# Three attentions in one kernel: order of the maxima phases, projections into the sum banks by halves of the channels

### What does this kernel compute?

```python
x = x + L0_xattn(layernorm(x), ctx, mask0, ...)     # a transformer layer, see below
x = x + L0_ffn(layernorm(x), weight, bias)          # clip to +-448, round x and weight to FP8 e4m3, product, bias
x = x + L1_xattn(layernorm(x), ctx, ctx, mask1, ...)  # the third attention, 16 heads of 16, masked
x = x + L1_ffn(layernorm(x), ...)                   # router, softmax, the best 2 of 8 experts

def L0_xattn(h, ctx, mask, ...):
    h = post_norm(mha(h, ctx, mask) @ co_w + co_b + h)   # the first attention: 77 keys
    h = post_norm(mha(h, h, None) @ so_w + so_b + h)     # the second attention: 256 keys
    return post_norm(gelu(h @ fi_w + fi_b) @ fo_w + fo_b + h)

def mha(x, ctx, mask):                              # 16 heads of 16 channels
    scores = q @ k.T / 4 + mask
    return softmax(scores) @ v
```

### What does the change do?

The list of phases is ordered anew in all three attentions. In the third attention the second half of the queries (`qs` 1) is selected between the second and the third maxima phase and copied by ScalarE, no longer by VectorE. In the first and third attention the maxima are transposed two groups at a time, by two `mt` phases in place of four. The copies of the values become a phase of their own (`v_copy`), and the products of the values are split by key tiles. The preparation of the FP8 weights (`w8_setup`) is cut in four pieces, and its second piece's steps stand earlier. The residual products become phases of their own (`resid`) and, with the output projection, write to `obank`; the projection goes by halves of the channels, for both halves of the tokens in turn. Several counts of dummy products are lower.

```diff
-             2: [("q", a), ("qs", a, 0), ("qs", a, 1)]}[a]
-    values = [("vproj", a, s) for s in STREAMS] if a < 2 else []
+             2: [("q", a), ("qs", a, 0)]}[a]
+    values = [[("vproj", a, s, t) for t in range(ATT[a]["kt"])] for s in STREAMS] if a < 2 else [[], []]
+    copied = [("v_copy", a)] if a < 2 else []
...
-    if ctx:
-        scores = maxima(0) + split(0) + maxima(1) + split(1) + values + maxima(2) + split(2) + mt(0) + ex(0, 0) + mt(1) + maxima(3) + split(3)
-        scores += ex(0, 1) + mt(2) + ex(1, 0) + mt(3) + ([("b_split",)] if a == 2 else []) + ex(1, 1) + pv(0, 0, 1)
-        scores += [("o_t", a, 0)] + pv(1, 0, 1) + [("ot", a, 0)]
+    if a == 0:
+        scores = maxima(0) + split(0) + maxima(1) + split(1) + maxima(2) + split(2) + values[0] + maxima(3) + split(3) + values[1] + mt(1)
+        scores += ex(0, 0, 1) + copied + mt(3) + ex(1, 0, 1) + pv(0, 0, 1)
+        scores += [("o_t", a, 0)] + pv(1, 0, 1) + [("ot", a, 0)]
+    elif ctx:
+        scores = maxima(0) + split(0) + maxima(1) + split(1) + [("qs", a, 1)] + maxima(2) + split(2) + mt(1) + ex(0, 0) + maxima(3) + split(3)
+        scores += ex(0, 1) + mt(3) + ex(1, 0) + [("b_split",)] + ex(1, 1) + pv(0, 0, 1)
+        scores += [("o_t", a, 0)] + pv(1, 0, 1) + [("ot", a, 0)]
     else:
-        scores = maxima(1) + values[:1] + maxima(3) + split(1) + maxima(4) + mt(0) + ex(0, 0) + values[1:] + maxima(6) + split(2)
-        scores += mt(1) + ex(1, 0) + maxima(5) + ex(0, 1) + maxima(7) + split(3) + mt(2) + ex(1, 1) + pv(0, 0) + ex(2, 0) + pv(0, 1)
-        scores += pv(1, 0) + mt(3) + ex(3, 0) + [("w8_setup", 0)] + pv(1, 1) + [("o_t", a, 0)] + ex(2, 1) + ex(3, 1) + pv(2, 0, 1)
-        scores += [("ot", a, 0), ("w8_setup", 1)] + pv(3, 0, 1)
-    return stack + scores + [("o_t", a, 1), ("ot", a, 1), ("ao_t", a), ("oproj", a)]
+        scores = maxima(1) + values[0] + maxima(3) + split(1) + maxima(4) + mt(0) + values[1][:1] + ex(0, 0) + values[1][1:] + maxima(6) + split(2)
+        scores += mt(1) + maxima(5) + ex(1, 0) + copied + ex(0, 1) + mt(2) + maxima(7) + split(3) + [("w8_setup", 0)] + ex(1, 1)
+        scores += pv(0, 0) + ex(2, 0) + pv(0, 1) + pv(1, 0) + ex(3, 0) + pv(1, 1) + mt(3) + [("w8_setup", 1), ("o_t", a, 0), ("w8_setup", 2)]
+        scores += ex(2, 1) + ex(3, 1) + [("ot", a, 0)] + pv(2, 0, 1) + pv(3, 0, 1)
+    return stack + scores + [("o_t", a, 1), ("resid", a, 0), ("ot", a, 1), ("resid", a, 1), ("ao_t", a), ("oproj", a)]
...
-        return ["dve"] if ph[1:] in ((0, 0), (2, 1)) or ph[1:] == (1, 0) and s == 0 else ["act"]
+        return ["dve"] if ph[1:] == (0, 0) or ph[1:] == (1, 0) and s == 0 else ["act"]
...
 def on_scalar(a, g):
-    return g == 0 or a == 1 and g < 3
+    return g < 2 or a == 1 and g < 3
+
+def turned_with(a, g):
+    return (g - 1, g) if ATT[a]["ctx"] else (g,)
...
-    ('z_t', 0): (24, 0), ('q', 0): (4, 0), ('mx', 0, 0): (0, 1), ('mt', 0, 0): (2, 0), ('mt', 0, 3): (1, 0),
-    ('ot', 0, 1): (2, 0),
-    ('ao_t', 0): (4, 0), ('z_t', 1): (13, 0), ('k', 1): (8, 0), 
-    ('ot', 1, 1): (4, 0), ('ao_t', 1): (5, 0), ('z_t', 2): (13, 0), ('ffn1', 0): (7, 0),
+    ('z_t', 0): (24, 0), ('q', 0): (4, 0), ('mx', 0, 0): (0, 1), ('mt', 0, 3): (1, 0),
+    ('ot', 0, 1): (0, 0),
+    ('ao_t', 0): (1, 0), ('z_t', 1): (13, 0), ('k', 1): (8, 0), 
+    ('ot', 1, 1): (1, 0), ('ao_t', 1): (2, 0), ('z_t', 2): (13, 0), ('ffn1', 0): (7, 0),
...
-    ('mt', 2, 0): (2, 0), ('mt', 2, 3): (1, 0), ('ot', 2, 0): (1, 0),
-    ('ot', 2, 1): (3, 0), ('ao_t', 2): (5, 0), ('z_t', 6): (13, 0), ('router',): (1, 0),
+    ('mt', 2, 3): (2, 0), ('ot', 2, 0): (1, 0),
+    ('ot', 2, 1): (0, 0), ('ao_t', 2): (2, 0), ('z_t', 6): (13, 0), ('router',): (1, 0),
...
                 elif ph == ("w8_setup", 1):
                     setup(v.tensor_copy(small, f8))
+                elif ph == ("w8_setup", 2):
                     setup(v.tensor_scalar(mag, raw8, FP8_MAX, -FP8_MAX, ALU.min, ALU.max))
                     setup(v.tensor_scalar(large, mag, 0.5, None, ALU.mult))
                     setup(v.tensor_copy(f8, large, saturate=False))
                     setup(v.tensor_copy(large, f8))
-                elif ph == ("w8_setup", 2):
+                elif ph == ("w8_setup", 3):
...
+                elif name == "resid":
+                    a, s = ph[1:]
...
+                    mm(obank[s][:, 0:D], ident, (R if a < 2 else X)[:, s, :], start=True, stop=False, skip_group_check=True)
                 elif name == "oproj":
                     a = ph[1]
                     wo = ATT[a]["w"] + "o"
                     weights_of(wo)
-
-                    for s in STREAMS:
-                        b = free(s, ph)
...
-                        mm(b[:, 0:D], ident, (R if a < 2 else X)[:, s, :], start=True, stop=False)
-                    for s in STREAMS:
-                        if c.unread(s, ("ao_t", a)):
-                            eng.wait_ge(*c.reader(s, ("ao_t", a)))
-                    for s in STREAMS:
-                        b = free(s, ph)
-                        fill(project(b[:, 0:D], lambda k: ao[:, k, tile(s)], lambda k: W(wo, k, 0, D), first=False), s, ph)
+                    for k in range(KC):
+                        if c.unread(k, ("ao_t", a)):
+                            eng.wait_ge(*c.reader(k, ("ao_t", a)))
+                        for s in STREAMS:
+                            last = mm(obank[s][:, 0:D], ao[:, k, tile(s)], W(wo, k, 0, D), start=False, stop=k == KC - 1, skip_group_check=True)
+                            if k == KC - 1:
+                                last.then_inc(c.counted("o_full", s), 1)
```

More of the change, by code:

```diff
@@ L154 @@
     + attention_phases(1)
-    + layernorm(2) + [("z_t", 2), ("ffn1", 0), ("mask_setup",), ("ffn1", 1), ("w8_setup", 2), ("ffn2",)]
+    + layernorm(2) + [("z_t", 2), ("ffn1", 0), ("mask_setup",), ("ffn1", 1), ("w8_setup", 3), ("ffn2",)]
     + layernorm(3) + [("k", 2), ("vproj", 2), ("x_add",), ("ex_hi", 0)]
@@ L170, in jobs_of @@
         return ["act" if s == 0 else "dve"]
-    if ph == ("oproj", 2):
-        return ["dve" if s == 0 else "act"]
     if name == "qs":
-        return ["dve"] if ph[1:] in ((0, 0), (2, 1)) or ph[1:] == (1, 0) and s == 0 else ["act"]
+        return ["dve"] if ph[1:] == (0, 0) or ph[1:] == (1, 0) and s == 0 else ["act"]
     if name == "ex" or ph == ("vproj", 2):
@@ L178, in jobs_of @@
         "ctx": ["act"], "q": ["dve"], "k": ["dve"], "qk": ["dve"], "ks": ["act"], "mx": ["dve"],
-        "ot": ["dve"], "oproj": ["dve"], "ffn1": ["act"], "z_fp8": ["dve"], "ffn8": ["act"],
+        "ot": ["dve"], "ffn1": ["act"], "z_fp8": ["dve"], "ffn8": ["act"],
         "router": ["dve"], "expert": ["dve"],
@@ L191, in rstd_count @@
     return sum(2 if m in ATT_OF_NORM else 1 for m in range(n)) + (s + 1 if n in ATT_OF_NORM else 1)
-Z_COUNT = {0: 1, 3: 2, 4: 3, 5: 4, 6: 5}
+Z_COUNT = {0: 1, 1: 2, 2: 3, 3: 4, 4: 5, 5: 6, 6: 7}
+O_COUNT = {1: 1, 2: 2, 3: 3, 6: 4}
 HI_COUNT = {}
@@ L256 @@
            "var_ready", "z_ready", "resid_ready", "x_biased", "pv_done", "o_full", "o_read_0", "o_read_1",
-           "fp16_ready", "feat_rounded", "feat_split", "gelu_split", "logits_ready", "expl_ready", "weights_ready",
+           "fp16_ready", "feat_rounded", "feat_split", "gelu_split", "x_copied", "logits_ready", "expl_ready", "weights_ready",
            "stack_ready", "wt_full", "wt_copied", "bias_full", "bias_read", "x_summed")
@@ L581, in _ @@
                             eng.wait_ge(rows_ready, 2)
-                        if c.unread(s, ("oproj", ATT_OF_NORM[n])):
-                            eng.wait_ge(*c.reader(s, ("oproj", ATT_OF_NORM[n])))
+                        if c.news("z_ready", s, Z_COUNT[n]):
+                            eng.wait_ge(sems["z_ready"][s], Z_COUNT[n])
                         g.tensor_tensor(R[:, s, :], Z[:, s, :], row[:, R_G1 if n == 1 else R_G2, :], ALU.mult).then_inc(c.counted("pool_step", s), 1)
@@ L662, in _ @@
                     a_.activation(ident_r[:, :], ident, ACT.Copy).then_inc(ident_ready, 1)
[L663 to L668, removed]
-                        for s in STREAMS:
-                            a_.activation(Vx[a][s][0:np_, 0:kt, :, 0:HD], obank[0][0:np_, s * S:s * S + kt * P].rearrange("p (t h d) -> p t h d", t=kt, d=HD),
-                                          ACT.Copy).then_inc(v_copied, 1)
-                elif name == "vproj":
+                elif ph == ("v_copy", 1):
+                    eng.wait_ge(v_full, 2)
+                    for s in STREAMS:
+                        a_.activation(Vx[1][s][:, :, :, 0:HD], obank[0][:, s * S:(s + 1) * S].rearrange("p (t h d) -> p t h d", t=TT, d=HD),
+                                      ACT.Copy).then_inc(v_copied, 1)
+                elif ph == ("vproj", 2):
                     a = ph[1]
@@ L720, in _ @@
                     eng.wait_ge(max_turned, 4 * ph[1] + ph[2] + 1)
-                    a_.activation(max_t[:, ph[2], :], obank[1][:, 0:S], ACT.Copy).then_inc(max_copied, 1)
```

(68 more changed lines are left out.)

### What does the profiler show before the change?

The page is one execution under the profiler, slowest core; times in us unless marked ns, Lnnn a source line. Parts: engine busy times, 40 slices in busy tenths (PEclk is TensorE's granted clock), DMA queues, the critical chain, the costliest instruction groups (busy, mean ns, idle before and its releaser), DMA issues.

```text
span 134.7 us, 2655 instructions; the slowest of 8 cores (133.9 to 134.7 us)
## 1 busy us (share of the span) xinstructions
PE 125.5 (93%) x998; PEld 103.6 (77%) x998; DVE 83.2 (62%) x250; ACT 61.8 (46%) x137; POOL 49.7 (37%) x93
## 2 busy tenths in 40 slices
PE   6987999999999999998999998899999999999990
PEld 6877986488898776646979997799787658887680
DVE  2426275356356985547584999763284386669872
ACT  4324537659377288753345804557414452050100
POOL 8600433605998551000380002426012699840000
PEclk9999999999999999999999999999999999999999
DMA  3999999830000008900000000000000000000002
GB/s 108 168 313 251 303 363 317 282 122 0 0 0 0 7 0 287 342 1 0 0 0 5 0 0 0 0 5 0 2 0 0 5 0 0 0 0 0 5 0 78
DMA packets 3920, 9.98 MB, mean 74 GB/s; under 512 B 1247, under 2 KB 2244, under 8 KB 3268
## 3 DMA queue, kind: packets, MB, share of 16 engines
q1 hardware_dynamic: 3764, 9.80, 23.0%
q10 hardware_dynamic: 144, 0.02, 0.2%
HBM read 9.55 MB, written 0.26 MB: 73 GB/s over the span
## 4 chain that ended last, share of the span: by engine, by line
PE 61%; DVE 24%; issue 4%; ACT 3%; POOL 3%; DMA 3%; DVEq 0%; POOLq 0%; ACTq 0%
PE ring L1181 11%; PE ring L1171 6%; PE obank L1192 5%; PE ring L1292 5%; PE ring L1287 4%; PE ring L1319 3%; PE ring L1351 3%; PE ring L1359 3%; DMA X<-in_x 3%; PE ring L1220 2%; PE obank L1181 2%; DVE stats L834 2%; PE obank L1334 2%; PE ring L1322 2%; PE ring L1406 2%
## 5 line engine op out<-in xcount | busy, mean ns | idle before, releaser
L1171 PE MATMUL ring<-busy 128*128 128x256 f32 x154 | 26.1, 316 | 1.8 <-POOL busy L502 1.1
L1171 PEld LDWEIGHTS ring<-busy 128*128 128x128 f32 x154 | 22.2, 212 | 3.0 <-POOL busy L502 1.1
L715 ACT ACTIVATE probs<-ring 77x512 f32<-77x512 f32 (+1 forms) x32 | 17.4, 593 | 6.8 <-PE ring L1359 6.5
L948 DVE TENSOR_REDUCE mxv<-ring 128x2 f32<-128x512 f32 x16 | 9.9, 684 | 1.9 <-PE ring L1322 1.9
L658 ACT ACTIVATE q_hi<-ring,col 128x256 fp32r<-128x256 f32 (+1 forms) x12 | 5.1, 426 | 11.8 <-PE ring L1181 11.5
L529 POOL TENSOR_TENSOR rstd<-mv,half_neg 128x1 f32<-128x1 f32 x6 | 3.3, 552 | 19.1 <-DVE mv L839 19.1
L547 POOL CAST mpad<-mxv 128x8 fp32r<-128x8 f32 x12 | 2.4, 197 | 21.3 <-DVE mxv L946 15.8
L566 POOL TENSOR_TENSOR w_lo<-w,w_hi 128x512 fp32r<-128x512 f32 x8 | 10.2, 1304 | 0.0
L921 DVE SCALAR_TENSOR_TENSOR q_lo<-ring,col,q_hi 128x256 fp32r<-128x256 f32 (+1 forms) x12 | 4.9, 418 | 7.9 <-ACT q_hi L658 7.7
L531 POOL TENSOR_TENSOR rstd<-mv,half_neg 128x2 f32<-128x2 f32 x4 | 2.8, 701 | 18.1 <-DVE mv L846 18.1
L946 DVE TENSOR_REDUCE mxv<-ring 128x4 f32<-128x308 f32 x16 | 6.8, 472 | 4.2 <-PE ring L1319 3.9
(11 more groups left out here) (215 smaller groups left out, 295.0 us busy)
## 6 DMA issues: line engine op xcount, KB each, us to landing
w<-in_weights SPq DMA_DIRECT2D x4, 1024.0 KB, 11.6
w<-in_weights SPq DMA_DIRECT2D x6, 256.0 KB, 8.5
w<-in_weights SPq DMA_DIRECT2D x2, 768.0 KB, 11.8
row<-in_rows SPq DMA_DIRECT2D x1, 1408.0 KB, 9.4
X<-in_x SPq DMA_DIRECT2D x1, 256.0 KB, 3.7
w_raw<-in_w_t SPq DMA_DIRECT2D x1, 256.0 KB
out<-X SPq DMA_DIRECT2D x2, 128.0 KB, 1.8
ctx_raw<-in_ctx SPq DMA_DIRECT2D x1, 77.0 KB
```

The costliest lines, as they stand in the source:

```text
L715: a_.activation(probs[s][0:np_, 2 * (gb % 2) + row_half(s, ph[3]), :], b[0:np_, :], ACT.Exp, scale=QSCALE).then_inc(c.counted("act_read", ...
L948: ins = v.tensor_reduce(mxv[:, gr, :, p, ph[2] // 2 % 2], b[:, :].rearrange("p (t k) -> p t k", t=TT), AX.X, ALU.max)
L1171: mm(b[:, 0:2 * P], busy[:, 0:P], busy[:, :], start=True, stop=True)
```

### How fast was the old version?

| | |
|---|---|
| median of 3 runs | 136.57 us (136.56 to 136.57) |
| profiled execution | 136.56 us |
| its span on the slowest core | 134.7 us (cores 133.9 to 134.7) |
| TensorE (PE) busy | 125.5 us, 93% of the span |
| VectorE (DVE) busy | 83.2 us, 62% |
| ScalarE (ACT) busy | 61.8 us, 46% |
| GpSimd (POOL) busy | 49.7 us, 37% |
| dummy products of PE, line 1171 | 154 records, 26.1 us |
| chain that ended last, by engine | PE 61%, DVE 24%, ACT 3%, POOL 3%, DMA 3% |

### What was expected?

TensorE was taken to set the pace, busy for 93% of the span, with the chain of waits on it through all three attentions. 136.57 - 1.5 - 0.6 = 134.5, less a little: 134.4 us, range 133.3 to 135.7.

### Faster or slower?

New time over old: 0.9924, so faster.

| | before | after |
|---|---|---|
| median | 136.57 us (4 runs) | 135.69 us (4 runs) |
| ratio, 95% interval | | 0.9924 [0.9905, 0.9943] |
| span of the slowest core | 134.7 us | 133.8 us |
| TensorE busy | 125.5 us | 123.3 us |
| dummy products | 154 records, 26.1 us | 137 records, 23.9 us |

The kernel is 0.9 us faster; 2.2 us were forecast. In some executions of every kernel, among them one of the four of the changed kernel and all of the first, second, fourth and sixth experiments', one or more cores show a lower granted TensorE clock (0.5 from about 100 to 120 us where a trace was kept) and the whole takes 137 to 151 us; the experiments are therefore compared by stretches on core 1, which kept the full clock, and by the spans of the cores that kept it in the profiled execution.

A forecast was written before the change was run, and what follows sets the result against it.

The forecast's parts named there:

- the third attention's maxima stretch: Third attention: mask product starts earlier, but the same work returns later, with short waits for ScalarE's copies; zero.
- The late selection of the queries: Third attention: queries' second half no longer precedes the first maxima; short waits for ScalarE's copies, net zero.
- The forecast's own way to the other side: ScalarE's copies delay exponentials, third attention's waits move GpSimd's chain 2.5 us later, for 137.0; slower given 0.07.
- The pairing of the maxima's transposes: Merged transposes of maxima: gain of zero to 0.3 us.
- The first attention: First attention: 0.3 us gained from residual products moved ahead of the output projection.
- The second attention's end: Second attention's end: FP8 weight steps moved ahead and first-half transposes moved, together 1.5 us, the largest term.
- the moved transposes: Second attention's end: first half's transposes leave the place between the last two weighings; copy starts some 0.7 us earlier.
- the 0.8 named: Second attention's end: FP8 weight steps move into VectorE's wait for exponentials, about 0.8 us off the path.
- The tails of the first two attentions: First and second attention: residual products moved free about 0.5 us, projection by halves gives 0.2 back; 0.3 each.
- The third tail: Third attention's tail: nearly nothing, as GpSimd splits expert weights until 116.11, then raises variances to their powers.
- the range's upper end: Whole kernel: forecast range 133.3 to 135.7 us around 134.4.

The follow-up runs named there:

- first: Changed kernel with the third attention's second half of queries selected before the first maxima phase, copied by VectorE: stretch 12.81 us, full-clock cores' median span 133.2.
- second: Changed kernel with the third attention's second half of queries selected before the first maxima phase, still copied by ScalarE: stretch 12.81 us, full-clock median span 133.4.
- fourth: Changed kernel with only the second attention's end (first-half transposes, FP8 weight steps) as before: full-clock cores' median span 134.7 us, against 133.6.
- sixth experiments': Changed kernel with the output projection by halves of the tokens in turn, not of the channels: full-clock cores' median span 133.3 us, against 133.6.

### Why the prediction fell short: the third attention gave back half of the gain

The forecast was 134.4 us, and 135.69 was measured. **The main cause is the third attention's maxima stretch (from the second stream's low part of the queries to the first weighing), forecast to cost nothing, which became 1.09 us longer (12.24 to 13.33 us), because TensorE now waits there twice for copies of the selected queries.** With that stretch alone put back as it was, the kernel took 134.78 us, 0.985 of the kernel before, and the stretch 12.16.

- *The late selection of the queries, called zero with "short waits".* This is the step that failed. The work itself was counted rightly (TensorE is busy for 4.37 and 4.46 us up to the third maxima phase), but in the old order the selection of the second half hid ScalarE's copy of the first half, and there was time for VectorE's copy of the second. In the new order both copies stand between a selection and a maxima product that needs it. A copy takes about 0.55 to 0.60 us, the mask products placed ahead of the wait cover only part, and TensorE waits 0.48 and 0.50 us. The forecast's own way to the other side had such waits move GpSimd's chain; they cost TensorE instead, and GpSimd's splits of the expert weights ended at 114.70 us, where they had ended at 116.11. With the maxima transposed one group at a time but the late selection kept, the stretch was still 13.20 us. With the selection first and the pairing kept it was 12.81, whether VectorE or ScalarE copied.

- *The pairing of the maxima's transposes, called zero to 0.3 us faster.* This step failed too, in the third attention, where the pairing makes things slower. With the selection first and the pairing kept, TensorE waits 0.51 us for the second group's maxima, and the stretch takes 12.81 in place of 12.2 us. The four orders, which differ besides by one dummy product, give 12.16 (neither; 12.24 in the kernel before), 12.81 (pairing alone), 13.20 (late selection alone) and 13.33 (both): the late selection fills the time in which the pair would wait, so the two together cost less than their sum, and undoing either alone gives back only 0.5 or 0.1 us.

- *The first attention, forecast to gain 0.3 us and at most some of the pairing's 0.3, gained 0.70.* 0.58 of it came ahead of the tail (the tail is the part from the transposes of the normalised sums on). ScalarE's eight exponentials, which ended at 25.85 before, now run in one piece from 20.69 to 24.89, and the copies of the values went to VectorE. No run tells apart how much belongs to the pairing and how much to the moved copies.

- *The second attention's end, forecast at 1.5 us for the weight steps and the moved transposes, gave 1.08.* Put back alone, this part cost 1.02 us. Counted from the first attention's last normalised token, the sums' copy came 0.44 earlier, not 0.7: the moved transposes (0.73 us from 56.24 on) still stand on TensorE ahead of that copy, now before the weighing, where TensorE had waited only 0.21 us for the exponentials. The wait behind the weight steps was worth the 0.8 named: the reciprocals came 1.23 earlier, 0.79 more than the copy. Behind the reciprocals' start 0.15 was lost: they no longer find their input complete, the second one starts only when the second transposes are done (60.09), and the normalisation begins 0.40 after the first reciprocal, not 0.25. From there to the next transposes both kernels take 0.34.

- *The tails of the first two attentions, forecast at 0.3 us each, gave 0.12 and 0.18.* The projection starts about 0.3 earlier after the first transpose, not 0.5 (1.36 us before, 1.09 and 1.05 after). The forecast took its old start from the chain (114.15), which counts a product from the end of the one before, and the end of ScalarE's half from the timeline (113.57). On the timeline alone the projection started at 113.98, 0.41 behind ScalarE's half, and the changed kernel starts it 0.14 behind. Of this gain 0.13 to 0.15 is given back, where 0.2 was forecast; with the projection by halves of the tokens 0.10 came back.

- *The third tail, forecast as nearly nothing since GpSimd's splits would hold it, gave 0.18 like the others.* The splits ended at 114.70, and GpSimd then waited 0.29 us for the variance, so they held nothing back.

The direction was right, and so was where the largest gain comes from. The size was wrong because a loss of 1.1 us had been counted as zero; that the range's upper end, 135.7, just held the time is luck. So is the sum of the gains up to the third attention, 2.0 us where 2.1 were forecast: the first attention gave 0.58 us ahead of its tail that the sum did not hold, the second attention's end gave 0.42 less than forecast and the two tails 0.30 less.

The Trainium skill's page "Perfetto Trace Analysis" advises, under "Optimization Strategy", to look for the gaps on the engine to be optimised and for what will end each of them. The traces agree: the two gaps of 0.48 and 0.50 us ahead of maxima products, ended by ScalarE's copies of the queries, are 0.98 of the 1.07 us by which the changed kernel reaches its third maxima phase later. For an order that exists only as a diff, the same question has to be put ahead of the run: what stands between each producer and its first reader?

### What carries over to other kernels?

When a phase is moved later, count what it covered at its old place, not only the work it takes along: here the selection products had hidden a copy of 0.6 us, and moving them opened two waits of 0.5 us on TensorE, which had had none there. Two moves that feed one another (here the late selection and the paired transposes) have to be tried in all four combinations, because undoing one alone showed a half and a tenth of the loss. Work that has a whole kernel's time to spare, such as the weight preparation here, belongs where its engine waits, and not between a transpose and its reader: without it the reciprocals came 0.79 us earlier behind the copy ahead of them.

### What did the runs show of the hardware that was not expected?

The granted clock of single cores fell to 0.5, which is 1.2 GHz, in the third attention's maxima, with the same program on the other cores at the full 2.4 GHz. The busy time by stretch of the kernel with the projection by tokens, of core 2 and then of core 1 in the same execution (stretch, length, busy us and instructions of PE, PEld, DVE, ACT, POOL, mean granted clock, DMA):

```profile
90.00:95.00 5.00, 4.91 (x28) 3.81 (x26) 1.39 (x3) 2.55 (x7) 1.01 (x2) 1.00 0.01 2
95.00:100.00 5.00, 4.26 (x33) 3.59 (x32) 1.73 (x4) 1.59 (x3) 0.83 (x4) 0.76 0.00 0
100.00:105.00 5.00, 5.00 (x30) 3.57 (x28) 0.86 (x2) 1.74 (x4) 0.41 (x2) 0.50 0.00 0
...
120.00:125.00 5.00, 4.57 (x25) 3.97 (x24) 2.29 (x11) 0.47 (x1) 0.57 (x2) 0.85 0.00 0
```

```profile
90.00:95.00 5.00, 4.91 (x30) 4.03 (x29) 1.39 (x3) 2.61 (x6) 1.28 (x2) 1.00 0.00 0
95.00:100.00 5.00, 4.01 (x39) 3.23 (x37) 1.73 (x4) 1.68 (x3) 0.82 (x4) 1.00 0.01 2
```

TensorE was busy for 4.91 us of the five before on both cores, and both had the first wait for the copied queries (`Qs`, on core 2 0.49 us up to 95.54). Core 2's clock was 1.00 from 96 to 97 us, 0.79 from 97 to 98 and 0.50 from 98 on, so it fell behind that wait and ahead of the second one; it came back between 120 and 125 us, and the core's span was 143.0 us against 133.3. The Trainium skill's page "TensorE: Matmul & The Clock Gate" says in Part 1 that the gate knows two rates and judges the array's recent activity in windows that run freely, whatever the kernel's start. The rows agree as to the two levels, and that some cores fall and others not under one program would fit. No run here shows that the waits are the cause, and these waits are not needed for a fall: with the second half of the queries selected first, which leaves no wait for `Qs`, core 2's clock fell between 101 and 102 us (0.64), behind the 0.5 us wait for the maxima.
